# Other weights for dealing side work out between the quads of an edge loop

## The edit

Three entries of the cost table grow: the 6 preparing steps from 1.0 to 3.0, the 8 steps of the keys' end from 1.2 to 2.6, and the 50 product steps from 2.2 to 2.9. The sum of the table goes from 574.8 to 633.0, and with it what is due after each quad, `sum(costs) / (PACE * NQ)`, from 4.17 to 4.60. No instruction is added or taken away; only the places between the quads at which steps are taken differ.

```diff
         PREPARE = 6
-        dense_cost = [1.0] * PREPARE
+        dense_cost = [3.0] * PREPARE
         for a, b, _ in DENSE:
             dense_cost += [0.9] * (b - a + 2) + [0.7] * (-(-HI // 4) + 1)
...
         PRODUCTS = -(-HI // 2)
-        costs = [1.5] * 3 + [2.6] * NT + [1.2] * 8 + cost_in_turn + [2.2] * (2 * PRODUCTS)
+        costs = [1.5] * 3 + [2.6] * NT + [2.6] * 8 + cost_in_turn + [2.9] * (2 * PRODUCTS)
```

## The program it belongs to

```python
xn = layernorm(x)
gathered = edge_weight[:, None] * xn[dst]
new_x = segment_sum(gathered, src, 6250)                 # the edges
gnn = tanh(batchnorm(new_x @ hamilton1)) @ hamilton2
k, v = ln(k), ln(v)                                      # 8 heads, from xn @ w_qkv + b_qkv
kv = einsum('bhnd,bhne->bhde', k, v) / HW
out = einsum('bhnd,bhde->bhne', q, kv)                   # linear attention over all nodes
mix = gelu((out + xn) @ w1 + b1) @ w2 + b2 + xn
x = x + gnn + mix
x = x + expert_ffn(layernorm(x))                         # 8 experts, the best 2 of each row
```

## The kernel as it stood

| | |
|---|---|
| time, median of 3 runs | 2195.88 us (2189.99 to 2204.8) |
| the profiled execution's own time | 2205.39 us |
| its span | 2204.1 us |
| PE busy | 1825.9 us (83%) |
| DVE busy | 1589.4 us (72%) |
| ACT busy | 1107.4 us (50%) |
| POOL busy | 1235.3 us (56%) |
| puts (L1148, POOL) x566 | 903.7 us busy, 269.3 us idle before them |

### One profiled run, no edit

How to read it: one execution, slowest core, us unless ns; L and a number is a source line. 1 busy time by engine, 2 the same in 40 slices (tenths; PEclk the granted TensorE clock), 3 DMA queues, 4 the chain that set the end, 5 groups by cost and what they waited for, 6 DMA issues and landing times. The chain is left out here.

```text
span 2204.1 us, 36469 instructions
## 1 busy us (share of the span) xinstructions
PE 1825.9 (83%) x10628; PEld 1523.4 (69%) x10647; DVE 1589.4 (72%) x5194; ACT 1107.4 (50%) x2255; POOL 1235.3 (56%) x799
## 2 busy tenths in 40 slices
PE   3689996778888888878787287864999999999999
PEld 1356675566666666667666145751999999999999
DVE  5766676887777887763333087568888998889887
ACT  2544452222233232332222015226899989999987
POOL 1467888687778878876878600000345444444543
PEclk7599998888889899988999589665999999999999
DMA  9968877677778787878887691232687887878775
GB/s 319 347 112 165 140 103 115 95 112 108 112 140 142 109 176 119 152 146 179 160 155 130 102 312 65 68 114 91 197 233 238 234 232 233 239 231 239 228 233 153
DMA packets 324272, 373.56 MB, mean 169 GB/s; under 512 B 36517, under 2 KB 284024, under 8 KB 324062
## 3 DMA queue, kind: packets, MB, share of 16 engines
q1 hardware_dynamic: 193932, 235.28, 34.6%
q0 software_dynamic: 101664, 101.02, 33.6%
q10 hardware_dynamic: 28466, 34.81, 5.2%
HBM read 225.25 MB, written 146.72 MB: 169 GB/s over the span
## 5 line engine op out<-in xcount | busy, mean ns | idle before, releaser
L1148 POOL DMA_INDIRECT acc_dram<-third x566 | 903.7, 1597 | 269.3 <-issue 147.7
L2136 POOL DMA_INDIRECT out<-node,small x105 | 179.7, 1711 | 332.0 <-DVE node L2066 217.9
L567 PE MATMUL bank<-work,third 128*128 128x256 f32 x1132 | 315.3, 424 | 48.9 <-ACT third L1102 45.2
L1989 PE MATMUL bank<-up_parts 128*128 128x256 f32 (+1 forms) x2688 | 331.3, 284 | 3.0 <-DVE up_parts L2020 2.9
L1989 PEld LDWEIGHTS bank<-up_parts 128*128 128x128 f32 x2688 | 325.8, 193 | 4.5 <-DVE up_parts L2020 4.5
L2002 PE MATMUL bank<-down_parts 128*128 128x256 f32 x2520 | 315.6, 285 | 0.0
L1102 ACT ACTIVATE third<-bank 128x512 f32<-128x512 f32 x283 | 168.1, 597 | 277.7 <-DMA acc_dram<-third 199.5
L2002 PEld LDWEIGHTS bank<-down_parts 128*128 128x128 f32 x2520 | 305.5, 192 | 0.0
L567 PEld LDWEIGHTS bank<-work,third 128*128 128x128 f32 x1132 | 230.6, 217 | 92.6 <-ACT third L1102 44.9
L1092 ACT ACTIVATE third<-bank 128x512 f32<-128x512 f32 (+1 forms) x142 | 84.7, 597 | 342.7 <-PE bank L556 337.6
L2119 POOL DMA_INDIRECT node<-xh_dram,small x105 | 120.7, 1149 | 227.0 <-DVE small L1808 195.3
(11 more groups left out here) (291 smaller groups left out, 2941.4 us busy)
## 6 DMA issues: line engine op xcount, KB each, us to landing
turned<-in_w_up SPq DMA_DIRECT2D x56, 1024.0 KB
turned<-in_w_down SPq DMA_DIRECT2D x56, 1024.0 KB
acc_dram<-fixed SPq DMA_DIRECT2D x15, 1280.0 KB, 10.2
work<-xn_dram SPq DMA_DIRECT2D x146, 128.0 KB, 3.2
work<-acc_dram SPq DMA_DIRECT2D x72, 256.0 KB, 4.6
work<-src_dram SPq DMA_DIRECT2D x141, 128.0 KB, 3.7
at_dram<-turned ACTq DMA_DIRECT2D x48, 256.0 KB, 4.1
work<-at_dram ACTq DMA_DIRECT2D x24, 512.0 KB, 4.8
```

The lines of the kernel that those rows point to most:

```text
L567: k = e.matmul(bank[3 + h][:, (u - t) * D:(u - t + 1) * D], B[:, u % (2 * QUAD), :], win[:, q % 3, :], start=True, stop=True)
L1148: e.indirect_dma_start(acc_dram[i], bass.IndirectOffsetOnAxis(put_i[:, t:t + 1], 0), M[:, t % (ROW_QUADS * QUAD), :], None, compute_op=ALU ...
L1989: k = e.matmul(ps, W1s[:, 2 * b + wp, q, h * P:(h + 1) * P], xTs[:, 2 * b + xp, q, 0:w], start=(q == 0 and (wp, xp) == TERMS[0]), stop=(q ...
L2136: e.indirect_dma_start(out, bass.IndirectOffsetOnAxis(slot_i[:, n:n + 1], 0), yb[:, i % 2, c, :], None, bounds_check=N - 1, oob_is_err=Fal ...
```

## Timing with the edit

Run time went up by 1.2%.

The changed kernel takes 2223.72 us (median of 4 runs, 2220.28 to 2225.36) against 2192.93 us for the kernel before (4 runs, 2187.88 to 2204.8): a ratio of 1.0115, 95% interval 1.0075 to 1.0155, so it is slower by 1.15%. The profiled execution took 2225.02 us, with a span of 2223.8 us. That span is 19.7 us above the one of before, less than the medians differ: the profiled execution of before, 2205.39 us, was longer than all four of its timed runs. So the traces show some 20 of the 31 us, 17.6 of them up to the end of the last put.

The account below looks back on a forecast made before the run. The prediction took GpSimd's successive puts to bound the edge loop. Gains of 7 us at the keys' end and some 8 us in the product, against 7 us for denser quads, net about 8 us less, gave 2188 us, range 2166 to 2210.

Parts of the forecast that it names:

- That GpSimd's puts set the edge loop in every stretch alike: Whole edge loop: successive puts, about 1.6 us each plus 0.25 us issue gap, set the time; only idle beyond can be won.
- That 10% more side work fits: Dense tiles' stretch: about 10% more side work per quad still fits under the puts, charged 0.1 us for 69 quads, 7 us.
- That the 8.6 us wait near the keys' end goes: Near the keys' end: GpSimd's one 8.6 us wait for the indices should mostly go, saving say 7 us.
- That the product's late rows, 23.6 us of waits put down to ScalarE, shrink by 8 us: Product's stretch: rows 23.6 us behind ScalarE shrink by a third with a sixth less work per quad, some 8 us.
- The way to the other side that was named: Dense stretch: dealt steps pace it, 7 fewer quads pass, costing 56 us less 15 won, 2237 us; slower by over 1%: 0.12.

## Looking back

### Why the prediction was wrong

The main cause of the slowdown is that the larger weights raise the sum of the table, and with it the steps dealt after every quad (four tiles of edges) by 10% (4.17 to 4.60); in the dense tiles' stretch these steps, and not GpSimd's puts of the rows into DRAM, set the pace. The 216 additions of the dense tiles took 566.4 us before and 564.1 us after, and in that time 271 puts went by instead of 283; with the three other tables tried in the same order of work they took 555.6 to 562.5 us. The rows of a quad came there every 8.55 us instead of 7.80, and 64 quads of puts took 22.8 us longer. Packing that stretch alone, by lower weights for its own steps, with everything else thinned, made the kernel before 1.37% slower; raising only the product's weight made it 0.83% slower; thinning only the keys' end and the tables, without the product, made it 1.05% faster.

**That GpSimd's puts set the edge loop in every stretch alike.** This step failed. The puts set it only where rows are ready early, as in the product's stretch, where they are ready about 16 us ahead of their put. In the dense stretch the rows of the kernel before were ready only 1 to 5 us ahead through most of quads 40 to 72. The views to ask are the waits of both sides: in 530:780 us ScalarE waited for puts only 4.1 us in the kernel before, and 3.8 us after, so its buffer of rows was practically never full. That was there to be read before.

**That 10% more side work fits, as VectorE is busy for 428 and TensorE for 455 of 550 us, at a price of 0.1 us a quad, 7 us.** This term failed with it: it was 0.35 us for each quad's puts and 22.8 us in all, for 0.75 us in the rows. Busy shares were read as room. But TensorE's time that is not busy was waiting, in order, for VectorE: before, in 530:780 us, 208.2 us of work and 34.9 us of waits for VectorE's additions; after, 199.0 and 46.5. A dense tile's step goes back and forth: VectorE makes two one-hots, TensorE multiplies them, VectorE adds the result into the matrix, and neither gets more than about a step ahead. VectorE takes all steps of a quad behind the masks of a later quad, TensorE takes half of them ahead of its own edge work. So TensorE stands at the first steps while VectorE makes masks, about 3 us, and its edge work is late by that. The kernel before has such quads too (at 541.87 us one waits 3.24 us): over the whole run of additions TensorE waited 84.6 us for them before and 88.1 us after, for five quads' edge work less. The change adds no new wait; it puts more steps, with their waits, into each quad. The timeline of the longest quad between 40 and 104 after, which took 12.22 us (columns: start, duration, engine, line, operation, operands, count, and in brackets the idle time ahead and its releaser):

```profile
539.12 0.69 DVE L888 TENSOR_TENSOR third<-work,third 128x512 f32<-128x512 int16 x1
...
539.72 1.11 DVE L891 TENSOR_SCALAR third<-fixed,third 128x128 f32<-128x128 f32 x4
...
542.05 0.43 DVE L784 TENSOR_SCALAR turned<-fixed,turned,third 128x128 f32<-128x128 f32 x1
...
542.80 0.41 DVE L797 TENSOR_TENSOR turned<-turned,bank 128x245 f32 x1
...
543.26 1.19 PE L499 MATMUL bank<-turned 128*128 128x245 f32 x2 [3.32 <-DVE turned L797]
...
544.24 1.92 PE L556 MATMUL bank<-third 128*128 128x128 f32 x8
...
545.95 3.50 PE L567 MATMUL bank<-work,third 128*128 128x256 f32 x8
...
547.90 0.60 ACT L1102 ACTIVATE third<-bank 128x512 f32<-128x512 f32 x1 [1.11 <-PE bank L567]
...
549.23 1.55 POOL L1148 DMA_INDIRECT acc_dram<-third  x1 [4.91 <-ACT third L1102]
```

VectorE begins the masks at 539.12 and returns to the steps at 542.05; TensorE stands idle for 3.32 us until the addition of 542.80, then does the edge products (L556, L567) slowly, and GpSimd waits 4.91 us for the rows. With VectorE's masks put between the halves of its steps, in TensorE's own order, that wait fell from 46.5 to 11.6 us in 530:780 us, the 216 additions took 518.8 instead of 564.1 us, and the changed table ran in 2176.35 us, below the kernel before; 34 us of the gain lie in the edge loop, some 14 us behind it in code that is the same. That shows that the dense steps cost as much as they do through the order in which the two engines take them, by the waits and by the clock that came with them; the shares of the two are not separated.

Timeline of that kernel, the same two edge products:

```profile
560.85 1.05 PE L556 MATMUL bank<-third 128*128 128x128 f32 x8
...
561.74 1.03 PE L567 MATMUL bank<-work,third 128*128 128x256 f32 x4
...
563.68 1.13 PE L567 MATMUL bank<-work,third 128*128 128x256 f32 x4 [0.91 <-ACT third L1103]
```

The eight matmul records of L556 take 1.05 us instead of 1.92, and those of L567 1.03 and 1.13 us instead of 3.50. The granted clock was 0.53 in 544:549.5 us of the first trace, nearly all of it at the lower of the two levels, 1.2 GHz, behind 538:544 us in which TensorE was busy for 2.48 of 6 us; it was 1.00 in 560.8:565 us of the second, the higher level, 2.4 GHz, behind 555:560.8 us with 3.92 of 5.8 us busy. These are two chosen quads: over 530:780 us a record of L556 took 340 ns in the mean after, 313 before and 280 with the masks between. The Trainium skill, "TensorE: Matmul & The Clock Gate" (What's actually happening), says that the array runs at 1.2 or 2.4 GHz according to how busy it has been; the trace agrees, with a granted clock of 0.88 and 0.97 in 530:780 us for the two orders. So in that quad a wait on VectorE was paid twice, as idle time and as slower products behind it. Among the tables with the old order the clock does not follow the waits, though: 34.9 and 46.5 us of waiting, before and after, came with the same 0.88.

The Trainium skill, "Perfetto Trace Analysis" (Optimization Strategy), says that the most contended engine can change from one regime of a kernel to the next, and that one should look, within a regime, for the gaps of the engine in question and for what ends them. The trace agrees: puts at 7.43 us a quad at the end of the loop, TensorE's work and waits filling 245.5 of 250 us in the dense stretch.

**That the 8.6 us wait near the keys' end goes, for 7 us.** The wait went, but hardly as time: the packed keys' loop had cost 4.4 us by quad 28, with the work at the keys' end spread quad 32 came 9.2 us later than before, quad 36 0.2 us later and quad 40 0.9 us earlier. The gain was 13.3 us of lead at quad 40 (the rows were ready that much further ahead of their puts), which the packed stretch then used up. Without the larger product weight that lead lasted, and the kernel took 2181.82 us against 2194.72.

**That the product's late rows, 23.6 us of waits put down to ScalarE, shrink by 8 us.** The direction was right, at half the size: 4.3 us, from 21.9 us behind at quad 104 to 17.6 at quad 136. But the reading under it was wrong, so the direction was partly luck. At every put so labelled in that stretch of the kernel before, its rows had been ready for 12.6 us or more: there were no late rows to shrink. The label fell only from 23.6 to 19.1 us.

**The way to the other side that was named, that the dealt steps pace the dense stretch, for 2237 us.** This is what happened, and it was given too little weight. The stretch kept its length (566.4 and 564.1 us), but three quads of puts fewer went by and not seven. It came to less than 2237 us because the rows' lead covered some 25 of the 48 us.

### What to carry to other kernels

A table that deals side work out by weights has a fixed sum of slots: thinning one stretch packs all others, so ask first which stretch has steps that set the pace, and give the room to that one. Whether a stretch has room is read from who waits for whom at the buffer between the two sides, not from busy shares; an engine that is 80% busy and waits in order for the rest has none. A view's label for a wait needs the same reading: if what it names was ready long before, the wait was for something else. Where two engines pass steps back and forth, let both take them in the same order relative to their other work; here that was worth 34 us in the edge loop.

### What was not expected of the hardware

The order of VectorE's work alone, with no change in TensorE's instructions, moved TensorE's granted clock in 530:780 us from 0.88 to 0.97. Over the 216 dense additions the same 1959 matmul records kept TensorE busy for 455.1 us in the one trace and 424.2 us in the other. It held in every run: the mean clock of the whole kernel was 0.887 to 0.892 in the four runs of the changed kernel and 0.906 to 0.917 in the ten with the other order.
